# A language-model tower on one core: TensorE adds a product of zeros to a bank of sums at every second beat

## The chip, the core and the metric

The kernel runs on one core of a Trainium2 chip. A core has five engines, each with its own list of instructions: TensorE (PE, matmuls; its weight loads are shown apart as PEld), VectorE (DVE), ScalarE (ACT), GpSimd (POOL) and SyncE (SP, which issues transfers). They meet at semaphores: an instruction raises one when it ends, and another engine's instruction waits for a count. The metric is the time of one execution on the device in microseconds (us), as the median of several. Less is better.

## The reference

128 sequences of 128 tokens pass through five layers with a residual stream of 192 channels: two Mamba blocks, a third one with another set of weights, a mixture of three attention experts, an attention of twelve heads, and an MLP. All is float32. What matters here is the selective scan of the three Mamba blocks, over 384 inner channels and 16 states:

```python
deltaA = jnp.exp(delta[..., None] * A)
dBu = delta[..., None] * Bm[:, :, None, :] * u[..., None]
...
y = jnp.einsum('bldn,bln->bld', h, Cm)
return y + u * D
```

h is the running state, h(t) = deltaA(t) h(t-1) + dBu(t). y is a sum over the 16 states n; it is this sum that TensorE makes.

## The kernel before

The work goes in groups of 4 sequences (512 columns, 4 x 128 tokens). Two groups make a round, and a round has 6 blocks: three Mamba layers for each of the two groups. There are 16 rounds: the first, 15 in a hardware loop and a last part that drains. A block k has 48 beats, one for each pair of a state n (16) and a third m of the 384 channels (3 of 128 partitions): x = 3n + m. So there are 96 blocks and 4608 beats.

For each x five things are done in turn, on a [128, 512] tile:

- POOL makes the input, `state[n % 4][m] = w * bw` (`make_input`, L726), three beats ahead.
- ACT makes the decay exp(delta * A) into a PSUM bank `dA` (L869), two beats ahead.
- DVE scans, `tensor_tensor_scan` (L1096).
- The state is weighed by C: on DVE for m = 0 (L1106), on POOL two beats later for m = 1 and 2 (`weigh`, L734).
- PE adds it to the sum, three beats later (`LAG` = 3): a matmul with the identity into the bank `y_sum[m]` (`scan_sums`, L434), which raises `summed`. POOL waits for `summed` before it overwrites one of the four state buffers.

A bank `y_sum[m]` is seeded by ACT with u * D (L896) at beats 2 to 4 and is read out by DVE (L1120) at beats 2 to 4 of the next block. `first_sum` is range(3): the sums x = 0, 1, 2 are the first into their banks and wait for `seeded` too.

Between these, at beats that tables at the top of the file set, stands all other work: the projections of the next block and of the attentions (`from_xT`, L409; L419, L445, L464, L469), the transposes (L403, L489), the scores (L562, L531 with L536), the products with the values (L504), and the MLP (L584). Their results go to two PSUM banks, `side0` and `side1`, which ACT or DVE empties. Every engine's list is written out by hand in the order of beats. On PE a beat's side work comes first, and the sum last, so a sum that waits holds back the next beat's side work.

A float32 matmul is shown as two records with a weight load each, so the 4608 sums are 9216 records.

Of the kernel before, what the change touches and what calls it, by code (L numbers as in the profile page):

```python
# [5 lines left out]
F32, BF16 = mybir.dt.float32, mybir.dt.bfloat16  # L6
# [3 lines left out]
P = 128  # L10
# [57 lines left out]
def upto(i, per, k):  # L68

    value = i * per + k  # L70
    return max(value, 0) if isinstance(value, int) else value
# [18 lines left out]
def tower(nc, A, out, scratch):  # L90
# [35 lines left out]
    with ExitStack() as ctx:  # L126
        def sb(name, shape, dt=F32):
            return ctx.enter_context(nc.sbuf_tensor(name, shape, dt))
# [35 lines left out]

        ident = sb("ident", [P, P])
        identb = sb("identb", [P, P], BF16)
        causal = sb("causal", [P, SEQS, P], BF16)
        ones = sb("ones", [1, P])
        rows = sb("rows", [P, B + 2 * SEQS], U32)
# [50 lines left out]
        y_sum = [ctx.enter_context(nc.psum_tensor(f"y_sum{d}", [P, 512], F32)) for d in range(MB)]  # L220
# [94 lines left out]
        def group_of(k):  # L315

            return k // SLOTS, k % SLOTS % S, k % SLOTS // S
# [18 lines left out]
        def behind(k, beat, lag):  # L336

            return (k, beat - lag) if beat >= lag else (k - 1, beat - lag + BEATS)

        first_sum = range(MB)  # L340
# [43 lines left out]
        def tensor_program(pe, part, i, numbering=False):  # L384
# [37 lines left out]
            def scan_sums(k, beat):  # L422
                k, x = behind(k, beat, LAG)
                if k < (0 if part == "first" else -1) or (part == "last" and k >= 0):
                    return
                _, s, l = group_of(k)
                n, m = divmod(x, MB)
                if m < DW:
                    pe.wait_ge(first_weighed, upto(i, SLOTS * NS * DW, (k * NS + n) * DW + m + 1))
                else:  # L430
                    pe.wait_ge(weighed, upto(i, SLOTS * NS * PW, (k * NS + n) * PW + m - DW + 1))
                if x == first_sum[m]:
                    pe.wait_ge(seeded, upto(i, SLOTS * MB, k * MB + m + 1))
                pe.matmul(y_sum[m][:, :], ident[:, :], state[n % HRS][:, m, :], start=False, stop=n == NS - 1,  # L434
                          skip_group_check=True).then_inc(summed, 1)

            def post(k, beat):
                _, s, l = group_of(k - 1)
                if beat in OUT:
                    p = OUT.index(beat)  # L440
                    pe.wait_ge(y_free, upto(i, SLOTS * MB, k * MB))
                    tile, filled = fill((0, k, "out", p))
                    for b in range(2 * p, 2 * p + 2):
                        for m in range(MB):
                            ins = pe.matmul(tile[:, (b % 2) * C:(b % 2 + 1) * C], gate[s][:, m, b * T:(b + 1) * T],  # L445
                                            out_w[:, l, m, :], start=m == 0, stop=m == MB - 1)
                    ins.then_inc(filled, 1)
# [140 lines left out]
            for name_, first, last in parts:  # L588
                if name_ != part:
                    continue  # L590
                for k in range(first, last):
                    for beat in range(BEATS):
                        if posts(part, k):
                            post(k, beat)
                        if part != "last":
                            before(k, beat)
                        at = tail_at(part, k, beat)
                        if at is not None:
                            r, s, beat_ = at
                            t = 2 * r + s  # L600
                            experts((r, s), beat_ - EX, t)
                            heads((r, s), beat_ - HE, t)
                            mlp((r, s), beat_ - ML, t)
                        if k >= 0:
                            scan_sums(k, beat)
# [10 lines left out]
        @block.tensor  # L616
        def _(pe):
            pe.wait_ge(set_up, 1)
            pe.wait_ge(loaded, LOADED)
            pe.wait_ge(consts, 2)  # L620

            for d in range(MB):
                ins = pe.matmul(y_sum[d][:, :], ident[:, :], out_w[:, :, :, :].rearrange("p l m c -> p (l m c)")[:, 0:N],
                                start=True, stop=True)
            ins.then_inc(sums_open, 1)
            tensor_program(pe, "first", 0)
            with pe.Fori(1, ROUNDS) as i:
                tensor_program(pe, "loop", i)
            tensor_program(pe, "last", ROUNDS)


        def sync_program(sp, part, i):
# [5 lines left out]
            def load_inputs(k, n):  # L638
                _, s, _ = group_of(k)
                if n == 0:  # L640
                    sp.wait_ge(bc_stored, upto(i, 16 * SLOTS, 16 * (k + 1)))
                    sp.sem_inc(gate_sp, 1)
                row = k * NS + n
                sp.wait_ge(in_ready, upto(i, SLOTS * BEATS, (row + 1 - ROWS) * MB))
                sp.sem_inc(gate_sp, 1)
                sp.dma_start(bw[row % ROWS][:, :], scratch[s:s + 1, 0, n, :].broadcast_to([P, N])).then_inc(bw_loaded[row % ROWS], 16)
# [154 lines left out]
        @block.gpsimd  # L801
        def _(pool):
            pool.memset(ident[:, :], 0.0)
            pool.memset(identb[:, :], 0.0)
            pool.memset(causal[:, :, :], 0.0)
            pool.memset(ones[:, :], 1.0)
            pool.memset(rows[:, B:B + 2 * SEQS], 0).then_inc(consts, 1)
            pool.wait_ge(consts, 1)
            pool.affine_select(out=ident[:, :], in_=ident[:, :], compare_op=ALU.not_equal, fill=1.0,
                               base=0, pattern=[[-1, P]], channel_multiplier=1)  # L810
            pool.affine_select(out=identb[:, :], in_=identb[:, :], compare_op=ALU.not_equal, fill=1.0,
                               base=0, pattern=[[-1, P]], channel_multiplier=1)

            pool.affine_select(out=causal[:, :, :], in_=causal[:, :, :], compare_op=ALU.is_ge, fill=MASKED,
                               base=0, pattern=[[0, SEQS], [-1, P]], channel_multiplier=1).then_inc(consts, 1)
            pool.wait_ge(rows_ready, 1)
            pool.tensor_copy(rows_now[:, :], rows[:, 0:SEQS]).then_inc(rows_picked, 1)
            pool.wait_ge(rows_picked, 1)
            for b in range(SEQS):
                pool.indirect_dma_start(out=fetched[:, b, :], out_offset=None, in_=A["emb"][:, :],  # L820
                                        in_offset=bass.IndirectOffsetOnAxis(ap=rows_now[:, b:b + 1], axis=0)
                                        ).then_inc(gathered, 16)
            first_links = pool_program(pool, "first", 0)
            with pool.Fori(1, ROUNDS) as i:
                loop_links = pool_program(pool, "loop", i)
            pool_program(pool, "last", ROUNDS)
            assert (first_links, loop_links) == POOL_LINKS, f"POOL_LINKS = {first_links, loop_links}"
            pool.wait_ge(gathered, GATHER * (2 * ROUNDS + 2))
# [564 lines left out]
```

## Time and profile before

| | us |
|---|---|
| median of 3 runs | 12189.17 |
| lowest and highest | 12187.38, 12189.84 |
| the profiled execution | 12176.7 |
| its span, first to last instruction | 12174.9 |

A busy share is the time in which an engine has an instruction under way, as a share of the span; for PE the records of neighbours overlap, so that it overstates. The clock is the share of TensorE's full 2.4 GHz that the chip granted; the records of the clock show 1.00 or 0.50. The chain of waits is followed back from an instruction, at each step to what released it or to the one before it on its engine: what stands on it takes time that nothing else hides.

### The profile page before, as it was taken

The numbers are of one execution on the slowest core, as the hardware profiler recorded it, in microseconds if no ns is written. First come the engines' busy times: TensorE is split into PE (matmuls) and PEld (weight loads), VectorE is DVE, ScalarE is ACT, GpSimd is POOL, SyncE is SP. The second block draws the span as 40 slices with busy tenths as digits, with TensorE's granted clock in tenths as the row PEclk, the third lists the DMA queues.
The fourth block names the chain that finished last, engine by engine and source line by source line (L and its number), as shares of the span: only waits on it lengthen the run. The fifth ranks groups of instructions, "written<-read, shape, count | busy, mean of one in ns | idle before, by whom it ended". The sixth has DMA issues, their size and how long they took to land. (4 is left out here: it accounts for less than half of the span.)

```text
span 12174.9 us, 153265 instructions
## 1 busy us (share of the span) xinstructions
PE 10120.2 (83%) x33042; PEld 5283.5 (43%) x33042; DVE 9171.8 (75%) x12055; ACT 7224.2 (59%) x12941; POOL 9878.7 (81%) x9216
## 2 busy tenths in 40 slices
PE   5788888888888888888888888888888888888887
PEld 2244444443444444444444444434444444444446
DVE  6777877777777777777878777777777777778771
ACT  4556565655666566666565666656665666665653
POOL 6988888878888888887888888788888888878870
PEclk8899999999999999999999999999999999999996
DMA  3222222222222222222222222222222222222220
GB/s 80 80 73 70 75 71 71 72 69 74 70 73 72 70 71 73 72 74 66 75 70 73 73 70 73 68 74 71 72 72 70 72 73 72 74 66 75 69 68 3
DMA packets 493046, 855.55 MB, mean 70 GB/s; under 512 B 71002, under 2 KB 92224, under 8 KB 492000
## 3 DMA queue, kind: packets, MB, share of 16 engines
q1 hardware_dynamic: 485472, 830.98, 23.0%
q0 software_dynamic: 6528, 13.38, 0.7%
q8 instruction: 320, 5.24, 0.2%
q14 instruction: 726, 5.95, 0.2%
HBM read 825.20 MB, written 18.94 MB: 69 GB/s over the span
## 5 line engine op out<-in xcount | busy, mean ns | idle before, releaser
L726 POOL TENSOR_TENSOR state<-w,bw 128x512 f32<-128x512 f32 x4611 | 5796.8, 1271 | 142.9 <-PE y_sum L434 107.9
L434 PE MATMUL y_sum<-state,ident 128*128 128x512 f32 x9216 | 5000.2, 650 | 427.5 <-POOL state L734 278.5
L734 POOL TENSOR_TENSOR state<-state,cw 128x512 f32<-128x512 f32 x3072 | 3907.7, 1272 | 1340.0 <-DVE state L1096 1338.6
L869 ACT ACTIVATE dA<-delta,decay 128x512 f32<-128x512 f32 x4610 | 3171.5, 690 | 2722.7 <-DVE state L1096 1591.5
L1096 DVE TENSOR_TENSOR_SCAN state<-dA,state 128x512 f32<-128x512 f32 x3072 | 3658.5, 1211 | 587.7 <-ACT dA L869 557.8
L434 PEld LDWEIGHTS y_sum<-state,ident 128*128 128x128 f32 x9216 | 1682.3, 205 | 1933.3 <-issue 1155.2
L1096 DVE TENSOR_TENSOR_SCAN dA<-dA,state 128x512 f32<-128x512 f32 x1536 | 1866.1, 1215 | 238.0 <-ACT dA L869 204.1
L409 PE MATMUL side<-xT,in_w 96*128 96x512 f32 x2328 | 1216.3, 648 | 224.3 <-DVE u L1161 138.2
L1106 DVE TENSOR_TENSOR state<-dA,cw 128x512 f32<-128x512 f32 x1536 | 1063.0, 692 | 160.7 <-DVE dA L1096 0.5
L1188 DVE TENSOR_REDUCE least<-side 128x4 f32<-128x512 f32 x480 | 329.8, 687 | 842.5 <-PE side L562 787.7
L1161 DVE SCALAR_TENSOR_TENSOR u<-side,conv_w,u 128x508 f32<-128x508 f32 (+2 forms) x873 | 647.5, 742 | 376.5 <-ACT u L933 355.9
L409 PEld LDWEIGHTS side<-xT,in_w 96*128 96x128 f32 x2328 | 458.1, 205 | 917.0 <-issue 607.0
L504 PEld LDWEIGHTS outputs<-vv,probsT 128*128 128x128 f32 x3840 | 540.8, 209 | 309.0 <-issue 197.5
L562 PE MATMUL side<-qk 32*128 32x128 f32 x3072 | 460.4, 291 | 140.2 <-ACT probs L983 55.6
L983 ACT ACTIVATE probs<-side,least 128x128 f32<-128x128 f32 x1920 | 543.0, 367 | 51.0 <-DVE least L1188 50.8
L562 PEld LDWEIGHTS side<-qk 32*128 32x128 f32 x3072 | 388.3, 194 | 403.9 <-issue 329.1
L504 PE MATMUL outputs<-vv,probsT 128*128 128x17 f32 (+1 forms) x3840 | 537.7, 276 | 25.7 <-ACT probsT L851 22.7
L403 PE MATMUL side<-ident,mixed 128*96 128x128 f32 x1280 | 234.9, 316 | 350.8 <-ACT mixed L907 330.7
L445 PEld LDWEIGHTS side<-out_w,gate 128*128 128x128 f32 x2304 | 379.7, 190 | 137.2 <-issue 103.2
L445 PE MATMUL side<-out_w,gate 128*128 128x192 f32 x2304 | 411.6, 329 | 26.4 <-ACT probs L983 17.2
L489 PEld LDWEIGHTS side<-ident,probs 128*128 128x128 f32 x1920 | 259.5, 158 | 384.3 <-issue 227.1
L464 PE MATMUL side<-u,x_w 128*44 128x512 f32 x582 | 298.5, 653 | 144.9 <-ACT u L944 144.9
(160 smaller groups left out, 10908.6 us busy)
## 6 DMA issues: line engine op xcount, KB each, us to landing
bw<-bc_dram SPq DMA_DIRECT2D x1539, 256.0 KB, 3.2
cw<-bc_dram SPq DMA_DIRECT2D x1537, 256.0 KB, 3.2
out_dram<-ht SPq DMA_DIRECT2D x32, 384.0 KB, 2.8
bc_dram<-x_dbl SPq DMA_DIRECT2D x97, 64.0 KB, 1.6
fetched<-in_emb_dram,rows_now POOLq DMA_INDIRECT x136, 3.5
in_w<-in_in_w_dram SPq DMA_DIRECT2D x1, 1152.0 KB
in_w<-in_in_w_dram SPq DMA_DIRECT2D x1, 576.0 KB
out_w<-in_out_w_dram SPq DMA_DIRECT2D x1, 576.0 KB
```

The source lines that it names most:

```text
L409: ins = pe.matmul(tile[0:m, :], weight(k), src[0:KC, k, :], start=k == 0, stop=k == CH - 1)
L434: pe.matmul(y_sum[m][:, :], ident[:, :], state[n % HRS][:, m, :], start=False, stop=n == NS - 1, skip_group_check=True).then_inc(summed, 1)
L445: ins = pe.matmul(tile[:, (b % 2) * C:(b % 2 + 1) * C], gate[s][:, m, b * T:(b + 1) * T], out_w[:, l, m, :], start=m == 0, stop=m == MB - 1)
L504: ins = pe.matmul(outputs[:, at * width:(at + 1) * width], probsT[(t0 + a) % 2][:, b, :], vv[:, b, a * width:(a + 1) * width], start=True, ...
L562: ins = pe.matmul(tile[:, at], qk[rows_, g, at], qk[rows_, HGS + g, at], start=True, stop=True)
L726: pool.tensor_tensor(state[n % HRS][:, m, :], w[s][:, m, :], bw[row % ROWS][:, :], ALU.mult).then_inc(in_ready, 1)
L734: pool.tensor_tensor(state[n % HRS][:, m, :], state[n % HRS][:, m, :], cw[row % ROWS][:, :], ALU.mult).then_inc(weighed, 1)
L869: act.activation(decays_bank(k, ("scan", x))[:, :], delta[s][:, m, :], ACT.Exp, scale=decay[:, l, m, n:n + 1]).then_inc(exp_ready, 1)
L983: ins = act.activation(probs[(t0 + a) % 2][:, b, :], tile[:, b * P:(b + 1) * P], ACT.Exp, bias=least[:, (t0 + a) % UNITS, b:b + 1], scale= ...
L1096: dve.tensor_tensor_scan(out=tile[:, :] if m < DW else to, data0=tile[:, :], data1=to, initial=0.0, op0=ALU.mult, op1=ALU.add).then_inc(sc ...
L1106: dve.tensor_tensor(state[n % HRS][:, m, :], tile[:, :], cw[row % ROWS][:, :], ALU.mult).then_inc(first_weighed, 1)
L1161: ins = dve.scalar_tensor_tensor(out=acc[:, :, lag:T], in0=x[:, :, 0:T - lag], scalar=conv_w[:, l, m, 3 - lag:4 - lag], in1=acc[:, :, lag: ...
```

## The change

Another matmul is put in front of the sum at odd beats: the tile `zeros` (128x128, bf16) as weights, the attention mask `causal` (128x512, bf16) as moving operand, added to `y_sum[m]`. The product is zero, and the bank keeps its value. Beat and x have opposite parity (x = beat - 3), so it stands in front of the even x, apart from x = 0 and x = 2, before which the bank has not been seeded. It stands ahead of the wait for the weighed state and has no wait of its own. `zeros` is cleared by POOL at the start. The diff is whole:

```diff
--- before.py
+++ after.py
@@ -164,6 +164,7 @@
 
         ident = sb("ident", [P, P])
         identb = sb("identb", [P, P], BF16)
+        zeros = sb("zeros", [P, P], BF16)
         causal = sb("causal", [P, SEQS, P], BF16)
         ones = sb("ones", [1, P])
         rows = sb("rows", [P, B + 2 * SEQS], U32)
@@ -425,6 +426,10 @@
                     return
                 _, s, l = group_of(k)
                 n, m = divmod(x, MB)
+                if beat % 2 and x != first_sum[m]:
+
+                    pe.matmul(y_sum[m][:, :], zeros[:, :], causal[:, :, :].rearrange("p b k -> p (b k)"), start=False,
+                              stop=False, skip_group_check=True)
                 if m < DW:
                     pe.wait_ge(first_weighed, upto(i, SLOTS * NS * DW, (k * NS + n) * DW + m + 1))
                 else:
@@ -802,6 +807,7 @@
         def _(pool):
             pool.memset(ident[:, :], 0.0)
             pool.memset(identb[:, :], 0.0)
+            pool.memset(zeros[:, :], 0.0)
             pool.memset(causal[:, :, :], 0.0)
             pool.memset(ones[:, :], 1.0)
             pool.memset(rows[:, B:B + 2 * SEQS], 0).then_inc(consts, 1)
```

PE's list at two places in the loop. First, behind the second half of the MLP's last product (L584 before, L589 now, as the lines have moved by five) where nothing but sums follows. The rows named REGISTER_ALU work out the count that the next instruction waits for; `y_sum0` to `y_sum2` are the three banks, `state0` to `state3` the buffers. Before:

```order
L584 MATMUL side1<-ffn_wo_sb,qk 128x192 x12
L429 REGISTER_ALU
L434 MATMUL y_sum0<-state1,ident 128x512
L431 REGISTER_ALU
L434 MATMUL y_sum1<-state1,ident 128x512
L431 REGISTER_ALU
L434 MATMUL y_sum2<-state1,ident 128x512
L429 REGISTER_ALU
L434 MATMUL y_sum0<-state2,ident 128x512
L431 REGISTER_ALU
```

Now:

```order
L589 MATMUL side1<-ffn_wo_sb,qk 128x192 x12
L434 REGISTER_ALU
L439 MATMUL y_sum0<-state1,ident 128x512
L431 MATMUL y_sum1<-causal,zeros 128x512
L436 REGISTER_ALU
L439 MATMUL y_sum1<-state1,ident 128x512
L436 REGISTER_ALU
L439 MATMUL y_sum2<-state1,ident 128x512
L431 MATMUL y_sum0<-causal,zeros 128x512
L434 REGISTER_ALU
L439 MATMUL y_sum0<-state2,ident 128x512
L436 REGISTER_ALU
```

Two matmuls with `zeros` (L431) now stand among the sums, ahead of the register work for every second sum; the sums keep their order.

Second, in the stretch of the twelve heads, where scores (L562, now L567), transposes of the probabilities (L489, now L494) and products with the values (L504, now L509) alternate with the sums. Before:

```order
L489 MATMUL side1<-ident,probs1 128x128 x4
L431 REGISTER_ALU
L434 MATMUL y_sum2<-state1,ident 128x512
L395 REGISTER_ALU
L562 MATMUL side0<-qk 128x128 x4
L429 REGISTER_ALU
L434 MATMUL y_sum0<-state2,ident 128x512
L504 MATMUL outputs<-vv,probsT1 128x17 x4
L431 REGISTER_ALU
L434 MATMUL y_sum1<-state2,ident 128x512
```

Now:

```order
L494 MATMUL side1<-ident,probs1 128x128 x4
L436 REGISTER_ALU
L439 MATMUL y_sum2<-state1,ident 128x512
L396 REGISTER_ALU
L567 MATMUL side0<-qk 128x128 x4
L431 MATMUL y_sum0<-causal,zeros 128x512
L434 REGISTER_ALU
L439 MATMUL y_sum0<-state2,ident 128x512
L509 MATMUL outputs<-vv,probsT1 128x17 x4
L436 REGISTER_ALU
L439 MATMUL y_sum1<-state2,ident 128x512
L469 MATMUL side1<-u,x_w 44x512 x3
```

Behind a beat's scores or transposes a matmul with `zeros` has come in where that beat is odd; at the even beats between them nothing is changed.

## Rows read from the trace of the kernel before

**Rows 1.** The page: header, then busy time, share and instructions of each engine.

```profile
span 12174.9 us, 153265 instructions
PE 10120.2 (83%) x33042; PEld 5283.5 (43%) x33042; DVE 9171.8 (75%) x12055; ACT 7224.2 (59%) x12941; POOL 9878.7 (81%) x9216
```

**Rows 2.** The chain of waits over one round, 11128 to 11870 us, by line.

```profile
by line: issue 18.2%; POOL state L726 15.9%; PE side L409 10.7%; POOL state L734 10.5%; PE y_sum L434 10.1%; DVE state L1096 4.3%; DVE dA L1096 2.9%; DVE u L1161 2.4%; PE side L419 1.7%; PE side L403 1.7%; ACT mixed L907 1.4%; PE side L584 
```

**Rows 3.** Busy time by engine in that round (count in brackets), then L434's alone.

```profile
core 0: us, PE busy (x) PEld busy (x) DVE busy (x) ACT busy (x) POOL busy (x), PEclk, DMA share, GB/s
11128.00:11870.00 742.00, 626.82 (x2074) 327.67 (x2075) 557.37 (x733) 446.29 (x803) 599.25 (x560) 0.93 0.24 69
...
core 0: us, PE busy (x) PEld busy (x), PEclk, DMA share, GB/s
11128.00:11870.00 742.00, 303.46 (x564) 101.92 (x564) 0.93 0.24 69
```

**Rows 4.** The same chain in order of time: start, us, what.

```profile
11345.72 3.90 PE side L584 x24
11349.62 7.74 PE y_sum L434 x18
```

**Rows 5.** The groups of one round on PE: busy, mean ns, idle before.

```profile
L434 PE MATMUL y_sum<-state,ident 128*128 128x512 f32 x564 | 303.5, 644 | 17.5 <-POOL state L734 11.6 <-ACT y_sum L896 5.9
```

**Rows 6.** The waits of that round: us in total, times, longest.

```profile
DVE least L1188 <- PE side L562: 44.0, 18, 6.1
ACT qk L851 <- PE side L409: 34.2, 26, 3.9
PE side L403 <- ACT mixed L907: 23.7, 7, 7.5
PE side L403 <- ACT w L907: 9.3, 2, 6.7
PE side L409 <- DVE u L1161: 9.1, 6, 3.0
PE side L464 <- ACT u L944: 7.7, 5, 2.7
```

**Rows 7.** The timeline of PE around L531: start, us, records, idle before.

```profile
5479.07 1.02 PE L434 MATMUL y_sum<-state,ident 128*128 128x512 f32 x2
5479.93 0.38 PE L531 MATMUL side<-causal,identb 128*128 128x512 bf16 x1
5480.24 1.16 PE L536 MATMUL side<-qk 64*128 64x128 f32 x8
```

**Rows 8.** The groups by form: L531 on PE, and L804 on POOL.

```profile
L531 PE MATMUL side<-causal,identb 128*128 128x512 bf16 x96 | 36.8, 383 | 23.6 <-ACT probs L983 22.5 <-ACT qk L851 0.9
...
L804 POOL MEMSET identb<- 128x128 bf16 x1 | 0.2, 204 | 0.0
```

**Rows 9.** Windows ahead of two falls of the clock, and behind them.

```profile
11185.40:11189.40 4.00, 3.73 (x14) 1.48 (x12) 3.90 (x5) 3.29 (x7) 3.01 (x3) 1.00 0.39 101
11189.50:11196.20 6.70, 4.58 (x9) 2.44 (x10) 3.25 (x5) 3.15 (x8) 3.68 (x3) 0.50 0.25 78
11332.20:11336.20 4.00, 1.78 (x5) 0.47 (x3) 3.48 (x4) 3.94 (x6) 3.37 (x3) 1.00 0.28 72
11336.30:11343.00 6.70, 4.54 (x14) 4.55 (x15) 2.65 (x4) 5.49 (x6) 3.96 (x5) 0.50 0.23 78
```

**Rows 10.** The timeline of PE around the first of these falls.

```profile
11178.80 1.88 PE L409 MATMUL side<-xT,in_w 96*128 96x512 f32 x4
...
11188.29 1.10 PE L434 MATMUL y_sum<-state,ident 128*128 128x512 f32 x2
11191.62 3.75 PE L409 MATMUL side<-xT,in_w 96*128 96x512 f32 x4 [2.22 <-ACT probs L983]
```

**Rows 11.** Windows: the same 48 beats in two rounds of the loop.

```profile
4695.79:4818.06 122.27, 100.57 (x316) 49.99 (x314) 101.05 (x152) 70.49 (x128) 99.72 (x99) 0.94 0.25 73
6173.25:6299.29 126.04, 103.84 (x316) 51.90 (x314) 101.00 (x152) 70.51 (x128) 99.87 (x99) 0.91 0.24 71
```

## The prediction

> **What bounds the kernel now.** I read the profile's header and busy shares first [rows 1]. No engine is full: PE 83%, POOL 81%, DVE 75%, ACT 59% of a span of 12174.9 us, and PE's share flatters it, since its records overlap. The granted clock tells the second thing: 0.917 over the whole span. The trace knows only two levels, 1.00 (2.4 GHz) and 0.50 (1.2 GHz), so 2 x (1 - 0.917) = 16.6% of the span, about 2020 us, passes at the low one.
>
> Then I took the chain of waits over one round of the loop, 742 us long, which holds 564 of the 9216 records of the sums (two records are one sum, so 282 of 4608) [rows 2, 3]. The reader is to see that the chain passes from engine to engine: POOL's two products have 26.4% of it, the projections on PE (L409) 10.7%, the sums on PE (L434) 10.1%, "issue" 18.2%. So the kernel is bound by a loop through all engines. PE carries that loop in some stretches, and in those any PE instruction that is added is paid in full. The longest pieces show such a stretch: 3.90 us of L584 and right behind it 7.74 us of nine sums, 18 records without a pause, until DVE and ACT can go on [rows 4]. In others, where POOL or DVE carry it, PE has time to spare.
>
> Last, where PE waits. In that round it idled 17.5 us ahead of the sums, 11.6 of them for the states from POOL; the rest of its idle time stands ahead of other instructions: 23.7 us ahead of L403 for ACT's normalised rows, 9.3 and 9.1 and 7.7 us ahead of L403, L409 and L464 [rows 5, 6]. The wait that the change names is thus a small part of PE's idleness.
>
> **The change, part by part.**
>
> *The added matmuls.* Of 48 beats 24 are odd, and at two of these the sum is a first one and is left out: 22 per block, 96 blocks, 2112 matmuls with their weight loads. The order shows them between the side work of a beat and the sum, in front of its wait; nothing else moves.
>
> *Price of one.* The kernel has one place with the same form, 128x512 in bf16 behind full-height weights: L531. The sum ahead of it takes its usual 0.86 us (5479.07 to 5479.93), and the next matmul starts 0.31 us behind L531's own start [rows 7]. Its busy time is 383 ns, which includes the emptying that a follower covers [rows 8]. Lower bound: an f32 record of 512 columns takes 0.43 us from start to start (7.74 / 18) [rows 4]; there are two such records to a product of that size, and if a bf16 one takes one pass where an f32 record takes two, it is 0.21 us. I take 0.31, by the nearest row, with 0.21 and 0.38 as ends. On this the Trainium skill, "TensorE: Matmul & The Clock Gate", Back-to-back issue gap, gives about 0.216 us for 512 columns at full clock; the trace's L531 is 0.1 us dearer, and by the page's figure the 187 us below would be about 130.
>
> *How many lie on the path.* The sums have 10.1% of 742 us of the chain = 75 us. At 0.86 us each, and 1.7 us for the part at the low clock, that is about 80 sums of the 282. 22 of 48 get a matmul ahead of them: 37 a round; 4608 / 282 = 16.3 such rounds: about 600. At 0.31 us that is 187 us. About one in nine is at the low clock (0.93 in that round means 14% of it [rows 3]) and costs twice: +21. Cost: 208 us. The other 1500 stand where another engine carries the chain. I cost them at nothing; what covers them is PE's idle time, somewhat over 100 us a round against 95 x 0.31 = 29 us of new work. If that cover fails it shows at the waits for PE that are not on the chain but have little behind them: DVE's minimum for the scores (44.0 us, 18 times a round) and ACT's copies of L409 (34.2 us, 26 times) [rows 6]. If half of the remaining ones came onto the path, it would be 1500 / 2 x 0.31 = 230 us more.
>
> *What the clock gives back.* What PE did before a fall, in two stretches: ahead of 11189.4 its records fill 3.73 of 4.00 us, most of them small products, and it then waits 2.22 us for ACT; ahead of 11336.2 they fill 1.78 of 4.00 us, and it waits for ACT's L1031. In the stretches of 6.7 us that follow the clock is 0.50 [rows 9, 10]. The low clock costs: the four records of L409 at 11191.62 take 3.75 us, at 11178.80 1.88 us [rows 10]. A rate of exchange comes from one block of 48 beats measured in two rounds, with the same instructions: 122.27 us at 0.94, 126.04 us at 0.91. The second has 22.7 us of low clock, the first 14.7, and takes 3.77 us longer: 0.47 us of time for each us of low clock [rows 11].
>
> How much low clock will go? One matmul of 0.2 to 0.3 us in about 5.3 us (two beats of 12174.9 / 4608 = 2.64 us) adds some 4 to 6% to what PE does, but it stands mostly directly behind other work, since PE idles only 17.5 us a round at the sums. Where PE waits for ACT ahead of L403, L464 or L584, which is where the falls come from, the new matmul has already run or comes later. I allow the share of idleness that stands at the sums, about 15%, as the upper end: 300 us of low clock, 141 us of time; and take half, 70 us. The lower end is nothing. At this place the Trainium skill speaks for the change: on "TensorE: Matmul & The Clock Gate", The HAM clock gate, it says that "the default state is throttled, and activity releases the throttle". By that rule alone more activity can only help; the trace agrees at the second fall, where PE had 1.78 of 4.00 us, and less clearly at the first; what that would be worth at its full is the first rival.
>
> *The zeros.* A buffer and a memset on POOL, like that of L804 (204 ns) [rows 8], before the weights are in: nothing. No engine waits for the new matmuls: they raise no semaphore; what is queued behind each is PE's sum and the rest of PE's program.
>
> **Sum.** 12176.7 (the profiled execution) + 208 - 70 = 12315. The median shown is 12.5 us above the profiled one, so 12327 us; +1.1%.
>
> **The rivals.**
>
> *1. The clock holds, and it is faster.* The place is the falls of the clock in the thin stretches, the price the same 208 us. It decides from the point where 208 / 0.47 = 440 us of the 2020 us of low clock go, 22%. For it: the second fall above follows a thin stretch, and a low stretch may also end earlier when PE has more to do in it. Against it: PE's long waits are not at the sums. If a third goes, 673 us, it is 316 us back: 12189 + 208 - 316 = 12081 us.
>
> *2. PE becomes the bound.* The 0.31 us fall also on the waits for PE with little slack, and the clock gives nothing: 12189 + 208 + 230 = 12627 us. For it: DVE and ACT wait for PE more than 40 times a round off the chain. Against it: POOL, at 81% and with 26% of the chain, has its own pace in whole stretches, and PE catches up there.
>
> *3. It comes out even.* Price at 0.21 us: 600 x 0.21 x 1.11 = 140 us, and the clock's upper end, 141 us: 12188 us, no change. This is also what it would be if PE's pieces on the chain stood beside another chain that is just as long; for that I see no row.
>
> *4. The matmuls do nothing for the clock.* They add zeros, and the trace does not show whether such work counts as activity. Then it is 12189 + 208 = 12397 us, within the forecast's own range.
>
> **How the numbers follow.** Forecast, own range 12230 to 12460: chance 0.50 (rival 4 in it). Rival 1: 0.24. Rival 2, above 12460: 0.12. Rival 3, within 0.2% (24 us, about what a measurement of this kernel can tell from no change): 0.14. Faster 0.24, same 0.14, slower 0.62. The range reaches into rival 1 down to 12110 and to the near part of rival 2, 12500.
>
> **What would show each step.** The new line should have 2112 records of about 0.38 us, and the next sum should start 0.2 to 0.4 us behind it. The idle time of PE ahead of the sums should stay near 17.5 us a round [rows 5]. In the nine sums in a row behind L584 there should be four or five new matmuls and the run should last 9 to 9.5 us in place of 7.74. The granted clock should be 0.92 to 0.93; 0.94 or more would be rival 1. POOL's and DVE's busy time should stay, and the added time should appear as their idle time: POOL L734 waiting for DVE's scan, DVE and ACT waiting for PE. The forecast is wrong if a round of the loop keeps its 742 us although the clock is unchanged (the chain's pieces on PE had slack), or if the low clock shrinks by over a fifth.

## The result: 1.8% slower, by PE's time and by more low clock

The changed kernel takes 12398.22 us (median of four, 12386.33 to 12446.15) against 12188.27 us before: 210 us or 1.8% longer, ratio 1.018 with a 95% interval of 1.016 to 1.020. The forecast was 12327 us, in the range 12110 to 12500.

Lines of the page of the kernel after, which answer to [rows 1]: busy us, share of the span and instructions of each engine, the clock in tenths over 40 slices, and the new matmuls with their busy time, mean ns and idle time before.

```profile
span 12444.3 us, 157490 instructions
...
PE 10662.0 (86%) x35154; PEld 5624.6 (45%) x35154; DVE 9196.6 (74%) x12055; ACT 7230.7 (58%) x12941; POOL 9885.2 (79%) x9217
...
PEclk8898998999999899898999989899899998989896
...
L431 PE MATMUL y_sum<-causal,zeros 128*128 128x512 bf16 x2112 | 869.7, 412 | 0.0
```

DVE, ACT and POOL are busy for the same time as before, within 25 us of 9171.8, 7224.2 and 9878.7. What is new is 2112 matmuls on PE, never preceded by idle time, and a clock that stands at 8 tenths in 13 of the 40 slices. The granted clock of this execution is 0.906, where it was 0.917. So 2 x 0.094 x 12444 = 2340 us pass at the low level (1.2 GHz), some 320 us more than before. The profiled execution is the longest of the four. The others had 0.910 to 0.912 and took 12386 to 12400 us, about 160 to 210 us more low clock than the profiled execution of the kernel before. (Most other executions of the kernel before had 0.914 to 0.916, or 2047 to 2096 us of low clock; against their middle it is about 30 to 50 us less.)

The chain over one round, 11367 to 12128 us, by line, beside [rows 2]:

```profile
by line: issue 23.2%; POOL state L731 18.0%; POOL state L739 10.7%; PE y_sum L439 8.6%; PE side L410 7.9%; DVE state L1102 3.4%; DVE dA L1102 3.2%; DVE u L1167 2.0%; PE side L420 1.9%; PE side L404 1.7%; PE side L589 1.4%; ACT mixed L913 1.
```

The sums have 8.6% of 761 us, 65 us, where they had 75 of 742: the matmuls did not drive every stretch onto PE. By the groups of that round PE idled 15.5 us ahead of the sums, before 17.5 [rows 5]:

```profile
L439 PE MATMUL y_sum<-state,ident 128*128 128x512 f32 x572 | 317.5, 652 | 15.5 <-POOL state L739 10.6 <-ACT y_sum L902 4.9
```

and by its waits (us in total, times, longest) DVE waited 58.5 us for the scores, before 44.0 [rows 6]:

```profile
DVE least L1194 <- PE side L567: 58.5, 19, 9.6
```

How one of them is paid shows where [rows 4] had the nine sums. This is the chain of the kernel after in order of time (start us, us, what):

```profile
11600.42 3.90 PE side L589 x24
11604.32 0.86 PE y_sum L439 x2
11605.18 0.22 PE y_sum L431
11605.39 1.72 PE y_sum L439 x4
11607.11 0.22 PE y_sum L431
11607.33 1.72 PE y_sum L439 x4
```

Each stands on the chain with 0.22 us (0.215 to 0.216 from start to start, as the median of those in front of a sum at the high clock), and the sums behind it keep their 0.43 us a record: the weight loads are covered on both sides. Nine sums and four new matmuls take 18 x 0.43 + 4 x 0.215 = 8.6 us. That is not the 0.31 us of L531 [rows 7], whose follower has weights of 64 rows.

The chain also says how many are paid. In the round above, 28 of the 132 new matmuls stand on it, with 7.6 us together. Over the last 4859 us of the span, as far as the chain can be followed back, it is 185 of them with 53.2 us; scaled to the whole span that would be about 136 us, an estimate.

The rest is the clock. These are the same 48 beats (block 3 of a round, the second Mamba layer of the second group) in three rounds of the kernel after, and a stretch inside the first. The columns are those of [rows 3]: PE, PEld, DVE, ACT, POOL, the clock, DMA.

```profile
4152.33:4297.86 145.53, 134.69 (x462) 76.36 (x462) 93.89 (x113) 82.79 (x164) 104.76 (x92) 0.82 0.19 61
6431.64:6564.27 132.63, 119.25 (x462) 68.07 (x462) 93.81 (x114) 82.67 (x164) 103.61 (x91) 0.93 0.21 65
2648.05:2782.61 134.56, 120.35 (x462) 68.48 (x462) 93.79 (x113) 82.63 (x164) 104.75 (x92) 0.92 0.21 66
4211.80:4235.60 23.80, 23.80 (x55) 12.26 (x54) 11.85 (x13) 12.02 (x19) 12.36 (x10) 0.50 0.07 23
```

And in the kernel before:

```profile
4080.56:4213.15 132.59, 114.71 (x440) 64.38 (x440) 93.72 (x113) 82.59 (x164) 104.72 (x92) 0.94 0.22 67
```

With its 22 more matmuls the block takes 132.63 or 134.56 us, 0 to 2 us more than before, when the clock stays up, and 145.53 us when a stretch of 23.8 us at 0.50 falls into it. That is 12.9 us for 52.4 - 18.6 = 34 us of low clock, 0.38 us for each. So the change costs this block little but the clock. Over 14 rounds of the loop the block took 132.5 us on average before, with 17 us of low clock, and takes 141.9 us now, with 43. The other five blocks of a round together took 607.3 us with 90 us of low clock and take 615.1 us with 85: they pay for PE's time, and the added low clock is all in block 3. Why the clock fell more often, although PE does more, is what the experiments had to find.

### The profile page after: what moved, and what is told of

It is laid out like the page before. It is cut to its first block and busy times, and to the rows that moved or that the text cites. A ratio compares the mean times of both kernels' runs of the same rounds, so it can differ in the third digit from the quotient of the medians.

```text
span 12444.3 us, 157490 instructions
## 1 busy us (share of the span) xinstructions
PE 10662.0 (86%) x35154; PEld 5624.6 (45%) x35154; DVE 9196.6 (74%) x12055; ACT 7230.7 (58%) x12941; POOL 9885.2 (79%) x9217
## 5 line engine op out<-in xcount | busy, mean ns | idle before, releaser
L439 PE MATMUL y_sum<-state,ident 128*128 128x512 f32 x9216 | 5081.5, 648 | 378.5 <-POOL state L739 254.6
L439 PEld LDWEIGHTS y_sum<-state,ident 128*128 128x128 f32 x9216 | 1775.2, 205 | 1651.8 <-issue 906.3
L431 PE MATMUL y_sum<-causal,zeros 128*128 128x512 bf16 x2112 | 869.7, 412 | 0.0
L509 PEld LDWEIGHTS outputs<-vv,probsT 128*128 128x128 f32 x3840 | 566.1, 217 | 308.8 <-issue 236.4
L567 PEld LDWEIGHTS side<-qk 32*128 32x128 f32 x3072 | 409.4, 204 | 380.1 <-issue 322.7
L509 PE MATMUL outputs<-vv,probsT 128*128 128x17 f32 (+1 forms) x3840 | 551.0, 280 | 32.4 <-ACT probsT L857 31.7
L567 PE MATMUL side<-qk 32*128 32x128 f32 x3072 | 485.7, 302 | 99.1 <-ACT probs L989 48.6
```

The source lines that it names most:

```text
L431: pe.matmul(y_sum[m][:, :], zeros[:, :], causal[:, :, :].rearrange("p b k -> p (b k)"), start=False, stop=False, skip_group_check=True)
L509: ins = pe.matmul(outputs[:, at * width:(at + 1) * width], probsT[(t0 + a) % 2][:, b, :], vv[:, b, a * width:(a + 1) * width], start=True, ...
L567: ins = pe.matmul(tile[:, at], qk[rows_, g, at], qk[rows_, HGS + g, at], start=True, stop=True)
```

## The experiments

The theory to begin with, A: the loss is a sum of two terms, PE's time on the path (about 600 matmuls at 0.215 us, and more for those at the low clock, 130 to 145 us) and 0.35 us for each us of low clock beyond the 2020 us of before. The rate of 0.35 is not measured by itself; the lines above give 0.38. The rival, B: it is all PE's time, and the low clock only follows. "Low clock" below is 2 x (1 - clock) x span of the profiled execution.

### 1. The same matmuls with 32 rows

```diff
-pe.matmul(y_sum[m][:, :], zeros[:, :], causal[:, :, :].rearrange(...)
+pe.matmul(y_sum[m][:, :], zeros[0:32, :], causal[0:32, :, :].rearrange(...)
```

> The added matmuls take 32 of the 128 rows of zeros and causal; columns, count and place stay. Theory A (the 210 us of the change are two things: PE time on the path, about 600 matmuls x 0.215 us = 130 us, and about 80 us of longer stretches at the low clock in the block with the second group's heads): PE time per matmul stays 0.215 us, so 12300 to 12420 us; if the full-height matmuls of zeros hold the clock up at all, this one has more low clock than the change (granted clock under 0.906) and is the slower of the two. Theory B (zeros count for nothing with the clock, all of it is PE time): the same time as the change within 10 us and the same clock, 0.906 to 0.912.

Measured: 12576.94 us, ratio 1.032 (1.031 to 1.034), clock 0.912. Both theories are out by 150 us or more, since the price wasn't 0.215. The timeline of PE (start us, us, records):

```profile
5108.22 1.02 PE L439 MATMUL y_sum<-state,ident 128*128 128x512 f32 x2
5109.18 0.38 PE L431 MATMUL y_sum<-causal,zeros 32*128 32x512 bf16 x1
5109.49 1.13 PE L439 MATMUL y_sum<-state,ident 128*128 128x512 f32 x2
5110.45 0.74 PE L509 MATMUL outputs<-vv,probsT 128*128 128x17 f32 x6
```

From the sum's start to the product's it is 0.96 us in place of 0.86, from there to the next sum 0.31, and that sum takes 0.96 too: 0.10 + 0.31 + 0.10 = 0.51 us for one matmul. In the change it is 0.22 (the start of L431 to that of the sum behind it):

```profile
5082.30 0.38 PE L431 MATMUL y_sum<-causal,zeros 128*128 128x512 bf16 x1
5082.52 1.88 PE L439 MATMUL y_sum<-state,ident 128*128 128x512 f32 x4
```

The first term with this price, 600 x 0.51 x 1.11, is 340 us, and the clock's 190 us of additional low clock x 0.35 are 67 us: 407 us, measured 390. So the two terms fit, with a price that was read only afterwards, and a product of another height than its neighbours costs over twice as much. A had also expected more low clock than in the change; it has 2212 us, the change 2180 to 2340.

### 2. None in block 3

```diff
-                if beat % 2 and x != first_sum[m]:
+                if beat % 2 and k % SLOTS != 3 and x != first_sum[m]:
```

> The added matmuls are left out in block 3 of each round (22 of 132 a round) and kept elsewhere. Theory A: the long low stretches in block 3 (52.6 us of low clock in most rounds, 16 us before) come from the matmuls there; without them block 3 goes back from 145.5 to about 133 us, so 16 x 10 = about 150 us are won back: 12230 to 12270 us, granted clock 0.917 or more. Theory B (PE time alone, spread evenly over the blocks): only a sixth of the 210 us goes, 12360 us, clock unchanged at 0.91.

Measured: 12350.27 us, ratio 1.013 (1.012 to 1.015), clock 0.912. That is B's number, against A's 12230 to 12270, and my idea that the matmuls in block 3 call up the low stretches there falls. But B isn't right either, for the long stretches are still in that block, which has the PE work of before again (441 records, one of them at the window's edge; this is one of 14 rounds):

```profile
1131.41:1269.74 138.33, 122.12 (x441) 68.62 (x442) 93.92 (x114) 82.63 (x164) 104.78 (x92) 0.88 0.20 64
```

It takes 138.33 us at 0.88, 5.7 us more than in the kernel before; over 14 rounds of the loop it takes 132.4 to 141.0 us. The matmuls in the other blocks are enough to bring the clock down here.

### 3. Matmuls of 32 columns

```diff
-y_sum[m][:, :], zeros[:, :], causal[:, :, :].rearrange(...)
+y_sum[m][:, 0:32], zeros[:, :], causal[:, 0, 0:32]
```

> The added matmuls have 32 columns in place of 512: the same number of instructions and weight loads at the same places, but hardly any streaming. Theory A: the PE time nearly goes (600 x 0.05 us = 30 us at most), but a shift of the beats may still make the clock fall at other places: 12190 to 12300 us, and the difference to before should follow the low clock at 0.35 to 0.47 us for each us. Theory B: 12200 to 12220 us with the clock of before, 0.917. If weight loads and not columns are the price, it stays near 12350 us.

Measured: 12296.44 us, ratio 1.009 (1.008 to 1.011), clock 0.913.

```profile
5025.81 1.02 PE L439 MATMUL y_sum<-state,ident 128*128 128x512 f32 x2
5026.67 0.18 PE L431 MATMUL y_sum<-causal,zeros 128*128 128x32 bf16 x1
5026.69 1.10 PE L439 MATMUL y_sum<-state,ident 128*128 128x512 f32 x2
5027.64 0.65 PE L420 MATMUL side<-o_w,t_xT 97*128 97x192 f32 x3
```

The product takes 0.02 us, but the sum behind it 0.95 in place of 0.86, I take it because nothing covers its weight load any more: 0.11 us together, where I had allowed 0.05. 600 x 0.11 x 1.11 = 73 us and 120 us of low clock x 0.35 = 42 us make 115; measured 109. Even matmuls that do next to nothing bring more low clock.

### 4. One matmul a round

```diff
-                if beat % 2 and x != first_sum[m]:
+                if beat == 7 and k % SLOTS == 0 and x != first_sum[m]:
```

> Only one matmul of zeros in a round (beat 7 of block 0), 16 in all: 3.4 us of PE time. Theory A': the low clock depends on how the stretches of the beats fall, and even so small a shift can move it: the time differs from 12187 us by 0.35 us for each us by which the low clock differs from 2020 us, anywhere from 12150 to 12270 us. Theory B: 12187 to 12192 us.

Measured in eleven executions: 12160.84 us, from 12103.83 to 12182.78 (before: 12182.60 to 12189.27 in thirteen), ratio 0.998 (0.997 to 0.999). The same 48 beats (block 2) in two rounds of it:

```profile
3201.73:3327.88 126.15, 103.73 (x316) 51.98 (x314) 101.25 (x152) 70.55 (x128) 99.88 (x99) 0.91 0.23 71
3942.41:4062.17 119.76, 98.64 (x316) 49.06 (x314) 99.99 (x152) 70.50 (x128) 99.83 (x99) 0.95 0.25 75
```

3.4 us of work on PE in a whole execution make it 4 to 83 us faster. In the profiled execution, the fastest of the eleven, block 2 takes under 120 us in 11 of 14 rounds of the loop, where before it took 122 to 126 us. B, with 12187 to 12192 us, is missed. The median is in the range that A' gave, and two of the eleven lie below it: a small shift of the beats seems to be enough to move the clock's term by tens of us. The rate of 0.35 is too low in this block: by the two lines it is 6.39 us for 22.7 - 12.0 = 10.7 us of low clock, 0.60 us for each.

### 5. The change with one matmul a round less

```diff
-                if beat % 2 and x != first_sum[m]:
+                if beat % 2 and (k % SLOTS or beat != 7) and x != first_sum[m]:
```

> The change with one of its 132 matmuls a round left out (beat 7 of block 0), 16 in all, 3.4 us of PE time. Theory A' (the clock's part of the loss hangs on where the beats fall against the clock, not on the matmuls as such): the long low stretches in block 3 come less often or more often, and the time differs from 12398 us by 0.35 us for each us of low clock, up to 80 us either way. Theory A (the part is caused by the number and kind of the matmuls): 12385 to 12400 us with low clock of 2200 to 2330 us.

Measured: 12435.66 us, ratio 1.021 (1.020 to 1.023), clock 0.909. It does less and takes 37 us longer than the change, though the two ranges overlap (12423 to 12464 us here, 12386 to 12446 there). Block 3 takes 134.6 to 145.6 us in it as in the change, only in another mixture. It speaks for A' again, but weakly: the four executions of the change itself lie 60 us apart.

### 6. Behind the sum

```diff
                 pe.matmul(y_sum[m][:, :], ident[:, :], state[n % HRS][:, m, :], ...).then_inc(summed, 1)
+                if beat % 2 and x != first_sum[m] and n < NS - 1:
+                    pe.matmul(y_sum[m][:, :], zeros[:, :], causal[:, :, :]..., start=False, stop=False, ...)
```

> The same matmul at the same beats, but behind the sum in place of ahead of its wait (2016 of them, since the last sum of a bank has none behind it). Theory A: the place makes no difference, as PE hardly ever waits at the sums: 12370 to 12430 us, granted clock 0.905 to 0.915. Theory D (its place ahead of the wait delays the sums, and POOL, which waits for them): with the sum first, half of the loss goes: 12250 to 12330 us.

Measured: 12329.67 us, ratio 1.012 (1.010 to 1.013), clock 0.919. It lies outside A's range and at the edge of what D gave, but the clock makes the difference: with 1997 us of low clock in place of 2340 it should be faster than the profiled execution of the change by 0.35 x 343 = 120 us, and it is by 12446.15 - 12330.52 = 116 us. The long stretches don't come up in it. For the place itself nothing is left over. D isn't needed; it isn't excluded, since no pair of runs has the same clock.

### 7. Twice as many

```diff
-                if beat % 2 and x != first_sum[m]:
+                if x != first_sum[m]:
```

> The matmul of zeros stands ahead of every sum but the first three of a block (4320 in place of 2112). Theory A (the time is 12187 + 600 x 1.11 x the price of one on PE, which was 0.215 us for the change, + 0.35 us for each us of low clock above 2020): twice the matmuls on the path, 1230 x 1.11 x 0.215 = 293 us, and the clock's term on top, 0 to 130 us: 12480 to 12610 us. If more zeros begin to hold the clock (granted clock over 0.917) the term is negative: 12350 to 12480 us. Theory C (PE runs out of idle time and everything it does falls on the path): over 12700 us.

Measured: 12339.49 us, ratio 1.013 (1.011 to 1.014), clock 0.936: 59 us faster than the change with twice its matmuls. Now they do hold the clock up, with 1580 us of low clock. The price on PE is there all the same: 293 us, less 440 x 0.35 = 154 us, gives 139 us; measured 152. My main range, 12480 to 12610 us, was missed: I had given the negative sign of the clock's term only as a side case, and the time lies 11 us under that one too.

### 8. Zeros where PE waits, not where the sums stand

Without the change's matmuls; at the beginning of chosen beats of the loop stand runs of 3 to 31 of them:

```diff
+FILL = {(0, 6): 20, (0, 20): 5, (1, 38): 10, (2, 43): 24, (4, 10): 20, (5, 10): 14, ...}
...
                     for beat in range(BEATS):
+                        if part == "loop" and beat >= LAG:
+                            for _ in range(FILL.get((k, beat - LAG), 0)):
+                                pe.matmul(y_sum[(beat - LAG) % MB][:, :], zeros[:, :], causal[:, :, :]...,
+                                          start=False, stop=False, skip_group_check=True)
```

> No matmuls at odd beats; instead runs of 3 to 24 of the same matmuls of zeros stand at 21 places of a round at the beginning of a beat, in front of the longest waits of PE in the trace of before (L403, L464, L409, L584, L419; 1.3 to 7.6 us), 167 a round in all. If zeros hold the clock and low clock costs 0.35 to 0.47 us for each us: granted clock 0.95 or more, half of the 2020 us of low clock gone, 350 to 470 us won less what doesn't fit into the waits: 11750 to 12000 us. If zeros count for nothing with the clock: clock at or under 0.917 and 12190 to 12500 us, since at the low clock the runs take twice as long and hang over the end of the waits.

There were 155 a round, not 167. Measured: 12060.47 us as the median of four executions, ratio 0.990 (0.987 to 0.992), clock 0.939. One of the four took 12531 us at a clock of 0.827, and I don't know why; the other three took 12028, 12037 and 12084 us. By these three it is faster than before by 151 us and not by 190 to 440: the low clock fell from 2020 to 1471 us only. Zeros do count as work with the clock; rival 4 of the prediction is out.

The second set: longer runs and more places.

> The targeted runs of zeros again (e5 had 155 of them a round at 21 places and took 12060 us at a clock of 0.939), now 278 a round at 37 places, where the trace of e5 still shows waits of PE of 1.3 us or more: longer runs at the old places and new ones. Theory A: the low clock falls from 1471 to about 700 us, 270 us won, less about 50 to 100 us of runs that hang over the end of a wait: 11850 to 11950 us at a clock of 0.96 or more. If the runs cost more than the clock gives back: 12060 us or above at 0.95 or more.

263 a round at 35 places were in fact placed. Measured: 11924.94 us, ratio 0.978 (0.977 to 0.980), clock 0.959: the fastest kernel of this study, 262 us under the kernel before. The time is in the range, though the low clock fell only to 978 us and not to 700. What such a run does, first in the kernel before, where PE waits 6.66 us for ACT; a window of 7 us behind the wait follows, with the clock as the third number from the end:

```profile
5722.52 1.08 PE L403 MATMUL side<-ident,w 128*96 128x128 f32 x4 [6.66 <-ACT w L907]
...
5722.00:5729.00 7.00, 6.48 (x15) 3.56 (x16) 3.26 (x4) 3.61 (x8) 6.37 (x11) 0.56 0.23 76
```

and then in this one, at the same place of the program:

```profile
5601.99 4.91 PE L598 MATMUL y_sum<-causal,zeros 128*128 128x512 bf16 x22
5608.81 0.64 PE L406 MATMUL side<-ident,w 128*96 128x128 f32 x4 [1.91 <-ACT w L916]
...
5609.00:5616.00 7.00, 6.50 (x23) 2.78 (x21) 4.13 (x5) 5.18 (x12) 6.00 (x11) 1.00 0.14 37
```

22 matmuls take 4.91 us of the wait and 1.91 us remain: they cost nothing, and the clock behind the wait is 1.00, where it was 0.56.

The third set, 320 a round:

> The targeted runs once more, now 339 a round at 47 places: longer where PE still waited over 1.2 us in e6 and new ones ahead of the last falls. Expected 11870 to 11930 us at a clock of 0.965 to 0.975, if each us of low clock is worth 0.25 to 0.35 us and 61 more matmuls a round stand mostly in waits. If they hang over the waits instead: over 11930 us.

320 a round at 44 places were in fact placed. Measured: 11941.29 us, ratio 0.980 (0.978 to 0.982), clock 0.962, 11 us over the range. It is 16 us slower than the second set with 70 us less low clock: the added ones, it seems, no longer fit into the waits. Filling wins nothing beyond this.

### 9. The price of the change at a clock that is held

The change's matmuls on top of the second set.

> The change's 2112 matmuls on top of the targeted runs of e6 (11925 us, low clock 983 us of 11931). It measures the price of the change where the clock is nearly always at its high level. Theory A (two terms: about 600 matmuls on the path at 0.215 us = 129 us of PE time, and 0.35 us for each us of low clock): 12030 to 12090 us with the granted clock at 0.955 to 0.965. If the change's matmuls lengthen the low clock by themselves, as in the change (+190 to +310 us), it comes out at 12110 us or more at under 0.95. If PE's time on the path was much less than 129 us, under 12000 us.

Measured: 11945.92 us, ratio 0.980 (0.979 to 0.982), clock 0.973:

```profile
core 0: 11935.8 us, clock 0.973
```

beside the second set's own

```profile
core 0: 11931.2 us, clock 0.959
```

The same 2112 matmuls that cost 210 us in the change cost 21 us here (4.5 us between the profiled executions). The low clock shrinks by 978 - 645 = 333 us, worth 117 us at 0.35, so PE's term is 4.5 + 117 = 121 us, against 129 by 600 x 0.215. The kernel as a whole came out under 12000 us, where I had said that PE's time on the path would be much less than 129 us. I read it otherwise, because I had let the clock stand still; but the 121 us rest on the rate of 0.35 and would be 138 us at 0.40. The chain can be followed back over the last 1034 us only; it has 34 of the change's matmuls with 7.8 us, about 90 us in all if scaled to the span, an estimate. So PE's term is not pinned better than to 90 to 140 us here.

### 10. The change with block 3 held up

The change whole, and 39 more matmuls a round in block 3 alone, at the second set's eight places there.

> The change whole, and in block 3 alone 39 further matmuls of zeros a round at 8 places in front of waits of PE. If the long low stretches in block 3 (52.6 us of low clock in 8 of 14 rounds, block 145.5 us; in the rounds without them 134.6 us) are the clock's part of the change's loss: they go, block 3 takes 129 to 134 us, 100 to 170 us are won: 12230 to 12300 us, low clock under 1900 us. If low clock there is only a mark of PE's waits and costs nothing: 12380 us or more, although the low clock shrinks.

Measured in ten executions: 12203.69 us (12199.58 to 12212.73), ratio 1.0016 (1.0006 to 1.0025), clock 0.929. Adding work won 195 us, and the time lies 26 us under my range; of the change's 210 us 17 remain. PE's part is still in it and is made up for by the clock: the low clock is 287 us under that of the kernel before, worth 100 to 115 us at 0.35 to 0.40; with the 26.6 us between the profiled executions that makes 127 to 141 us for PE. One round's block 3, to be read beside the windows of the section on the result:

```profile
4091.37:4222.60 131.23, 121.83 (x492) 68.83 (x501) 93.83 (x114) 82.51 (x164) 103.49 (x91) 0.97 0.21 66
```

131.23 us at 0.97 with 492 records (501 weight loads, so nine are missing), where the change had 145.53 at 0.82 with 462. The edit takes nothing off PE, so the low clock is a cause and no mark: 12446.15 - 12203.3 = 243 us between the profiled executions for 2340 - 1733 = 607 us of low clock, 0.40 us for each. Block 3's own gain, about 11 us a round, is the larger part of it; block 4 has less low clock too. B is out.

### The runs against the two terms

Time beyond the kernel before, all in us. PE's term is the number on the path x the price x 1.11, the clock's 0.35 x the change in low clock. The profiled execution is used for the change, the medians elsewhere.

| kernel | PE | low clock | clock's term | sum | measured |
|---|---|---|---|---|---|
| the change | 143 | +320 | +112 | 255 | 269 |
| 32 rows | 340 | +190 | +67 | 407 | 390 |
| not in block 3 | 119 | +150 | +53 | 172 | 163 |
| 32 columns | 73 | +120 | +42 | 115 | 109 |
| behind the sum | 137 | -23 | -8 | 129 | 143 |
| twice as many | 293 | -440 | -154 | 139 | 152 |

The six agree to within 20 us. That leans on the profiled execution of the kernel before, whose 2020 us of low clock are fewer than the 2047 to 2071 us of its middle executions. With the middle clocks of all executions on both sides the sums are about 202, 398, 168, 105, 111 and 117 us, and further 235 for one matmul less (measured 250), -26 for one matmul a round (-26) and 25 for experiment 10 (17). So nine kernels agree to within 35 us, with a rate that was set beforehand and prices that were read in these runs.

## Why the prediction was right, and where it was not

**That the kernel gets slower, and by how much.** The time lay in the range and the sign was right, but two of the terms were wrong, and they made up for each other in part, which is luck: 208 - 70 = 138 us were forecast; 210 us were measured, and the two-term sum splits them into 143 for PE and about 60 to 110 for the clock.

**The number on the path** (37 a round, 600) was somewhat high. Now 8.6% of 761 us for the sums gives about 71 sums a round, 33 of them with a matmul ahead: 530. The matmuls themselves stand on the chain 28 times in that round, which makes about 460. More of them than I assumed stand there at the low clock, so that their time, about 136 us by the chain, is near the 143 us of 600 x 0.215 x 1.11.

**The price of one** failed. I took 0.31 us by L531, the nearest row; it is 0.215 us. The row was near in form and not in its neighbours: L531 is followed by weights of 64 rows, and the change's matmul stands between products of full height. Experiment 1 shows that this is what the 0.1 us is for, 0.51 us where the heights differ on both sides. The lower bound in the text, half of an f32 record, was the better row. And "TensorE: Matmul & The Clock Gate" in the Trainium skill, with its 0.216 us for 512 columns in the section Back-to-back issue gap, was right here, with 0.215 to 0.216 us measured; I set it against L531 and decided for the row.

**What the clock gives back** failed in its sign, and is the step that was missing from the forecast: 70 us back, where the runs show about 60 to 110 us more. I reasoned that matmuls which aren't where PE waits can't help much, and took "not much" as the worst case. But they are not neutral. They shift the beats against each other, and this kernel's clock answers to shifts: one matmul a round wins up to 83 us (experiment 4), one less of the change's 132 loses 37 in the median, with overlapping ranges (experiment 5), matmuls in the other blocks lower the clock in block 3 (experiment 2). A term of about 100 us either way belonged into the range on that ground. Two rounds of one block that took 122.27 and 126.04 us with the same instructions [rows 11] had shown it before; I used them for the rate of exchange only.

**The rate of exchange** was 0.47 us for each us of low clock and is 0.35 to 0.40 over the whole kernel. It is not one number: 0.38 in block 3, but 0.60 in block 2 (experiment 4), from which my pair of rounds came too. I had taken one block for the whole.

**That PE's waits are not at the sums** held, 15.5 us a round where it was 17.5 [rows 5], and it is the useful part: experiment 8 put the same matmuls where the waits are and won 262 us. "The default state is throttled, and activity releases the throttle" (the same page of the Trainium skill, The HAM clock gate) agrees in its second half with experiments 7, 8 and 10, which had 1580, 978 and 1733 us of low clock. By that rule alone more activity can only help, and that is not the whole of it: in the change more activity came with 2340 us of low clock in place of 2020.

**The signs that I named.** The record of about 0.38 us came (376 to 379 at the high level), the four or five matmuls among the nine sums too (four). The nine sums behind L589 last 8.6 us and not 9 to 9.5. The clock should have been 0.92 to 0.93 and was 0.906 to 0.912. The added time showed as idle time of POOL, DVE and ACT, as forecast.

**The rivals.** The first (the clock holds, and it is faster) didn't come; it comes when the zeros stand in PE's own waits (experiment 8). The second (PE becomes the bound) didn't come. The third had the right price, 140 us, and the clock's sign wrong. The fourth gave 12397 us, within 2 us of the median, and its mechanism is false: zeros count with the clock (experiment 8). A number that fits is no proof of its story.

What is open: which shift of which beat opens the long low stretch in block 3, and why it closes late. That it is a shift at all is argued from experiments 2, 4 and 5, and no run shows it by itself. They do show that it needs no matmul in the block (experiment 2), comes in the change, with 32 rows and with one less, and not with 32 columns or behind the sum. I have no rule that tells beforehand which.

## What to carry to other kernels

Work that is to keep TensorE's clock up belongs in front of TensorE's own long waits, as long as the wait minus a small rest; spread evenly over the beats, a part of it lands on the path and pays 0.22 us each. Before counting on or out an effect of the clock, compare equal stretches of the same trace: if they differ by some per cent with the same instructions, any edit may move the clock's term, up or down. And read a price from a row whose neighbours are alike too, not only its own form.

## What the runs showed of the hardware that I had not expected

- A bf16 product of 512 columns costs 0.215 us between f32 products of the same height, 0.31 us when one of 64 rows follows (L531), and 0.51 us when it has 32 rows itself among products of 128 (experiment 1).
- 32 columns in place of 512 save only about half of 0.215 us: 0.11 us remain, most of it in the sum behind (0.95 in place of 0.86 us, experiment 3).
- Products of zeros can hold the clock up: between the change and experiment 9, 2340 us of low clock went to 645 us with zeros alone.
- Twice as much idle work can be faster than half of it (12339 against 12398 us), and 16 short matmuls in an execution can win 4 to 83 us.
- What a us of low clock costs differs from stretch to stretch of one kernel: 0.38 us in block 3, 0.60 us in block 2.
